# One one-hot of each node block made on ScalarE instead of VectorE in a graph network kernel

### What does this kernel compute?

```python
h = relu(layernorm(x))
# first network, 3 layers
for i in range(3):
    max_val = segment_max(h[src], dst); sum_exp = segment_sum(exp(h[src] - max_val[dst]), dst)
    agg = where(degree > 0, max_val + log(maximum(sum_exp, eps)), 0)
    h = 0.5 * h + 0.5 * relu(layer_norm(concat([h, agg]) @ W_l[i].T + b_l[i]))
x = x + h
# second network
h = relu(layernorm(x))
m = silu(silu(concat([h[src], edge_attr_9, edge_attr_8]) @ W1 + b1) @ W2 + b2) @ W3 + b3
aggregated = segment_sum(m, dst)
u = concat([h, aggregated])
x = x + h + sigmoid(u @ G + gb) * layer_norm(silu(layer_norm(u @ U1 + ub1)) @ U2 + ub2)
```

### Which lines change?

The last pair's VectorE instruction makes only the first window's one-hot (588 elements). The second window's is made by ScalarE: two Squares of (key - column number), each of one tile of edges, behind the evictions with m = 3 and 4, and one Relu of 1 - square / unit^2 behind that with m = 5, which writes the one-hot. TensorE waits for a semaphore of ScalarE ahead of window 21, and the squares lie in a part of a staging buffer.

```diff
@@ -61,6 +61,7 @@
 SLOT_OF = [u % (HOT_SLOTS - 1) if u < PAIRS - 1 else HOT_SLOTS - 1 for u in range(PAIRS)]
 BATCH_AT = BATCH // 2
 TILES = 2 * WT
+SQUARES_AT = 3
 KEY_UNIT = 2.0 ** -10
 NO_DST = 1 << 20
 LAST_OF_BANK = [max(m for m in range(PAIRS) if m % 3 == n) + 1 for n in range(3)]
@@ -222,6 +223,7 @@
                  for t in (carve(2 * BLK // 2 + J * FIRST_COLS // 2 + 1, HOT_COLS * P // 2),
                            stageT[:, :, :].rearrange("p s c -> p (s c)")[:, 0:HOT_COLS * P // 2])]
         over_stage = stage[:, :, :, :].rearrange("p s t f -> p (s t f)")
+        squares = over_stage[:, 0:WT * WCOLS // 2].bitcast(BF16).rearrange("p (c i) -> p c i", i=WT)
         iota_s = over_stage[:, 2 * GT * P - HOT_COLS * P // 2:2 * GT * P].bitcast(BF16).rearrange("p (c n) -> p c n", n=HOT_COLS)
         first_parts = carve(2 * BLK // 2, J * FIRST_COLS // 2 + 1).bitcast(BF16)[:, 0:J * FIRST_COLS]\
             .rearrange("p (a c) -> p a c", a=J)
@@ -781,6 +783,8 @@
                         m = k // 2
                         pe.wait_ge(bank_free, PAIRS * j + (PAIRS + m - 2 if m >= 3 else LAST_OF_BANK[m]))
                         pe.wait_ge(hot_ready, PAIRS * j + m + 1)
+                    if k == WB - 1:
+                        pe.wait_ge(act_hot_ready, j + 2)
                     for i in range(WT):
                         last = pe.matmul(ps[:, bank, 0:WCOLS], hot_b[b][:, :, (k % BATCH) * WT + i], hot_a[:, slot, k % 2, :, i],
                                          start=(i == 0), stop=(i == WT - 1))
@@ -1139,7 +1143,23 @@
                             .then_inc(block_part, 1)
                         act.wait_ge(block_part, PAIRS * j + m + 1)
                         act.sem_inc(bank_free, 1)
-
+                        last_window_hots(j, m)
+
+                def last_window_hots(j, m):
+
+                    if m == SQUARES_AT:
+                        act.wait_ge(act_hot_ready, j + 1)
+                    if SQUARES_AT <= m < SQUARES_AT + WT:
+                        t = m - SQUARES_AT
+                        act.activation(squares[:, :, t], iota_w[:, :, t], ACT.Square, scale=-1.0,
+                                       bias=keyT_a[:, bass.ds(WB * j + WB - 1, 1), t]).then_inc(square_ready, 1)
+                    if m == SQUARES_AT + WT:
+                        act.wait_ge(square_ready, WT * (j + 1))
+                        act.wait_ge(win_counted, WB * j + WSLOTS)
+                        act.activation(hot_a[:, SLOT_OF[PAIRS - 1], 1, :, :], squares, ACT.Relu, scale=-1.0 / KEY_UNIT ** 2,
+                                       bias=ones[:, 0:1]).then_inc(act_hot_ready, 1)
+
+                act.sem_inc(act_hot_ready, 1)
                 exponential(0, first_parts)
                 with act.Fori(0, J // 2) as i:
                     for r in range(2):
@@ -1783,8 +1803,9 @@
 
                 def pair_hots(j, u):
 
-                    keys = keyT_a[:, bass.ds(WB * j + 2 * u, 2), :].unsqueeze(2).to_broadcast([P, 2, WCOLS, WT])
-                    dve.tensor_tensor(hot_a[:, SLOT_OF[u], :, :, :], iota_w[:, :, :].unsqueeze(1).to_broadcast([P, 2, WCOLS, WT]),
+                    n = 2 if u < PAIRS - 1 else 1
+                    keys = keyT_a[:, bass.ds(WB * j + 2 * u, n), :].unsqueeze(2).to_broadcast([P, n, WCOLS, WT])
+                    dve.tensor_tensor(hot_a[:, SLOT_OF[u], 0:n, :, :], iota_w[:, :, :].unsqueeze(1).to_broadcast([P, n, WCOLS, WT]),
                                       keys, ALU.is_equal).then_inc(hot_ready, 1)
 
                 dve.wait_ge(masks_stored, 6 * DMA)
```

### What does the profiler show before the change?

How to read it: one execution, slowest core, us unless ns; L and a number is a source line. 1 busy time by engine, 2 the same in 40 slices (tenths; PEclk the granted TensorE clock), 3 DMA queues, 4 the chain that set the end, 5 groups by cost and what they waited for, 6 DMA issues and landing times.

```text
span 3280.6 us, 60498 instructions
## 1 busy us (share of the span) xinstructions
PE 2868.8 (87%) x18211; PEld 2190.2 (67%) x18211; DVE 1497.4 (46%) x2261; ACT 1473.3 (45%) x2453; POOL 1564.0 (48%) x1663
## 2 busy tenths in 40 slices
PE   4499999949999968989898999999888989899894
PEld 3388888839989965655555566565555556556563
DVE  5999999973435542222222222222222222222227
ACT  2466666632332223444444444444444444444456
POOL 4000000000000007777777777777777777777765
PEclk9999999979999979999999999999999999999995
DMA  3133333329979965777777776777677767677652
GB/s 108 59 152 142 157 137 157 144 111 348 365 303 365 342 230 160 195 194 190 191 190 189 189 195 189 193 190 191 189 195 188 192 187 195 185 196 191 188 163 69
DMA packets 355148, 632.41 MB, mean 193 GB/s; under 512 B 42566, under 2 KB 251017, under 8 KB 336092
## 3 DMA queue, kind: packets, MB, share of 16 engines
q1 hardware_dynamic: 299973, 519.99, 47.8%
q0 software_dynamic: 54128, 110.18, 14.9%
q10 hardware_dynamic: 1001, 1.66, 0.1%
HBM read 391.13 MB, written 240.52 MB: 193 GB/s over the span
## 4 chain that ended last, share of the span: by engine, by line
PE 38%; POOL 30%; DMA 12%; issue 12%; DVE 7%; ACT 1%; POOLq 1%; DVEq 0%; ACTq 0%
POOL arena L632 28%; PE ps L769 17%; DMA arena<-p_tab,m_idx 11%; PE ps L785 8%; PE ps L943 4%; PE ps L962 2%; DVE arena L1787 2%; PE ps L952 2%; PE ps L940 1%; POOL arena L645 1%; PE ps L670 1%; PE ps L817 1%; PE ps L658 0%; POOL arena L573 0%; ACT arena L1137 0%
## 5 line engine op out<-in xcount | busy, mean ns | idle before, releaser
L632 POOL DMA_INDIRECT arena<-p_tab,m_idx x1563 | 1474.9, 944 | 1630.1 <-issue 1591.7
L2009 DVE TENSOR_TENSOR_SCAN arena<-arena,ps 128x512 f32<-128x512 f32 x391 | 500.5, 1280 | 1022.7 <-ACT ps L1260 1022.7
L943 PEld LDWEIGHTS ps<-ident,arena 128*128 128x128 f32 x3126 | 389.8, 196 | 509.8 <-DMA arena<-p_tab,m_idx 408.9
L962 PEld LDWEIGHTS ps<-w_fold,arena 128*128 128x128 f32 x3128 | 564.5, 201 | 205.1 <-issue 205.1
L943 PE MATMUL ps<-ident,arena 128*128 128x128 f32 x3126 | 466.9, 294 | 196.6 <-DMA arena<-p_tab,m_idx 195.4
L1255 ACT ACTIVATE arena<-ps 128x512 f32<-128x512 f32 x391 | 233.4, 597 | 877.5 <-PE ps L943 877.5
L962 PE MATMUL ps<-w_fold,arena 128*128 128x192 f32 x3128 | 602.5, 338 | 0.0
L769 PE MATMUL ps<-arena 128*128 128x195 bf16 (+1 forms) x4802 | 481.0, 248 | 32.2 <-DVE arena L1729 31.6
L769 PEld LDWEIGHTS ps<-arena 128*128 128x128 f16 x4802 | 416.4, 98 | 48.4 <-DVE arena L1729 31.7
L940 PE MATMUL ps<-arena,weights 17*128 17x512 f32 x782 | 440.0, 642 | 1.3 <-issue 1.3
L1137 ACT ACTIVATE arena<-ps 128x588 f16<-128x588 f32 (+1 forms) x539 | 348.1, 646 | 187.2 <-PE ps L785 174.0
(11 more groups left out here) (255 smaller groups left out, 1588.1 us busy)
## 6 DMA issues: line engine op xcount, KB each, us to landing
arena<-count_d SPq DMA_DIRECT2D x98, 1568.0 KB, 8.5
scan_rows<-arena SPq DMA_DIRECT2D x391, 384.0 KB, 3.4
arena<-keep_d SPq DMA_DIRECT2D x391, 256.0 KB, 4.6
count_d<-arena SPq DMA_DIRECT2D x49, 1568.0 KB, 5.2
arena<-p_tab,m_idx POOLq DMA_INDIRECT x1563
arena<-attr_in SPq DMA_DIRECT2D x391, 34.0 KB
p_tab<-ends SPq DMA_DIRECT2D x12, 256.0 KB, 5.4
wide<-hT_d SPq DMA_DIRECT2D x1, 1617.0 KB
```

The lines of the kernel that those rows point to most:

```text
L632: pool.indirect_dma_start(m_rows[:, k, t, :], None, p_tab, bass.IndirectOffsetOnAxis(ap=m_idx[:, k, t:t + 1].bitcast(U32), axis=0))\
L943: last = pe.matmul(x[:, t * P:(t + 1) * P], m_rows[:, k, t, :], ident[:, :], start=False, stop=(t == tiles_of - 1), skip_group_check=True)
L962: last = pe.matmul(m_back[h][:, t * ROW:(t + 1) * ROW], m_scan[:, k % SCAN_RING, e_at:e_at + P], w_fold[:, :], start=True, stop=True)
L2009: dve.tensor_tensor_scan(m_scan[:, k % SCAN_RING, :], m_mask[:, k, :], m_term[k % TERM_RING], before, ALU.mult, ALU.add).then_inc(e1.scan_ ...
```

### How fast was the old version?

| | |
|---|---|
| median of three runs | 3278.91 us (3268.95 to 3291.37) |
| the profiled execution's own time | 3282.34 us |
| its span in the profile | 3280.6 us |
| granted TensorE clock, mean | 0.951 |
| busy: PE, DVE, ACT, POOL | 87%, 46%, 45%, 48% |

### Did it help?

The edit cost 0.71% of the run time.

The changed kernel takes 3307.71 us (median of 19 runs, 3285.39 to 3313.55) against 3278.91 before (19 runs, 3268.54 to 3291.37). The ratio is 1.0071, with a 95% interval of 1.0051 to 1.0091: slower by about 0.7%, where 0.4% faster was forecast.

A forecast was written before the change was run, and what follows sets the result against it. The prediction took VectorE to set the pace of the edge counting, with TensorE following closely. From 3279 us it took 15 us saved on VectorE and added 2 us for ScalarE's passes, giving 3266 us, range 3252 to 3283.

The forecast's parts named there:

- VectorE sets the pace before, and loses 0.31 us a block, 15 us in all: Edge counting: VectorE, busy 100.00 us of 100, bounds the 10.83 us block; 588 elements fewer save 15 us over 49 blocks.
- TensorE's own way round a block (10.47 us) is short enough to follow: Edge counting: TensorE needs 10.83 - 0.36 = 10.47 us against VectorE's new 10.52, so nearly all of the saving arrives.
- The three passes take ScalarE about 1.4 us a block: Edge counting, ScalarE: Squares about 0.42 us each and Relu 0.66, scaled from evictions at 0.84 ns a column.
- ScalarE's row, 9.1 + 1.4 = 10.5 us, just fits the new period: Edge counting: evictions back to back with 0.18 us between need about 9.1 us; with the passes 10.5, just the new period.
- The idle time in which the passes were to fit: ScalarE in a counting block: the first Square has about 0.4 us of idle time to fill, the second 0.60.
- The three pairs of banks take up the delay of the Relu: Edge counting: the Relu delays the next eviction about 0.5 us; banks, nearly 2 us until reused, absorb it; 2 us allowed.
- The strongest way to the other side: Edge counting: at 0.84 us a pass ScalarE's block is 11.6 us, kernel about 3317 us; slower by over 1%: 0.07.
- The margin that all hung on, 10.5 against 10.52 us: Edge counting: ScalarE's forecast block of evictions and passes, 10.5 us, against VectorE's new block of 10.52 us.

### Why was the prediction wrong?

The forecast was 3266 us, in a range of 3252 to 3283; the kernel took 3307.71 us, 0.7% more than before. A block is one of 49 of the counting stage, with eleven evictions on ScalarE; the passes are the two Squares and the Relu that ScalarE got. **The main cause:** the three passes made ScalarE's row of work 10.90 us a block, longer than VectorE's 10.54, so ScalarE took over the pace in all 49 blocks, and with the gaps at the blocks' borders (0.27 us) a block took 11.17 us for 10.83 before. Taking only ScalarE's wait for the end of its own evictions out of the changed kernel (0.18 us, eleven times a block) brought the block to 10.52 us and the counting stage from 548.1 to 515.2 us, while the same edit in the kernel before changed nothing (530.0 for 529.9).

- *VectorE sets the pace before, and loses 0.31 us a block, 15 us in all.* Right, at 0.29 and 13.6 us. With VectorE's shorter instruction alone, and no passes on ScalarE, the block went from 10.83 to 10.54 us, the counting from 529.9 to 516.3 us.
- *TensorE's own way round a block (10.47 us) is short enough to follow.* Right as far as the saving goes, by the same run.
- *The three passes take ScalarE about 1.4 us a block.* This size missed. By the starts of its evictions they take 0.57 + 0.50 + 0.75 = 1.82 us. I had scaled them from evictions, which have no per-partition bias and don't leave out every second element of what they write. A Square of 294 columns took 636 ns for the 420 forecast, the Relu 786 for 660. The Trainium skill (ScalarE: Activation LUTs, What ACT_TABLE_LOAD costs) states 280 ns + 0.833 ns a column with a per-partition bias, an estimate of 525 and 770 ns. The traces agree within 16 ns for the Relu (786) and for a Square that writes its results side by side (541). The Square as it was took 95 ns longer, which is what leaving out every second element costs.
- *ScalarE's row, 9.1 + 1.4 = 10.5 us, just fits the new period.* This is the step that failed: with the passes at their measured size it is 9.08 + 1.82 = 10.90 us, past the 10.54 that VectorE needs. The idle time in which the passes were to fit (0.4 and 0.60 us) held the 0.18 us wait for the eviction's end too, and a Square starts only behind that, 0.24 us after the eviction. To that come gaps: at the border of two blocks the last pair but one and the next block's first pair use the same banks with one pair between, so TensorE waits for the late eviction and ScalarE then for TensorE. That adds (1.07 + 0.83) / 2 - 0.68 = 0.27 us a block by the starts (1.07 and 0.83 us from the small eviction to the next in turn, 0.68 without a gap). 10.90 + 0.27 is the 11.17 measured, as it must be, since all terms are read from the same row of starts.
- *The three pairs of banks take up the delay of the Relu.* Wrong, though less at the Relu than at the border: in 100 us TensorE's matmuls waited for a bank 13 times, 9 of them at a block's border (0.36 us) and 4 behind the eviction that the Relu had delayed (about 0.2 us, every second block). In the kernel before, TensorE waited for no bank in the same 100 us. Banks take up a delay only if the row behind them has time to catch up, and this one had none.
- *The strongest way to the other side (ScalarE becomes the limit, 0.84 us a pass, 3317 us)* is what happened, with 0.61 us a pass. I had given 7% to a kernel slower by over 1%, which it isn't, and 90% to within 1%; so the band of the chances held, while the range, the direction and the pacing engine didn't. The margin that all hung on, 10.5 against 10.52 us, was smaller than the error of my estimate.

The length of the row is not the whole account of what passes can cost: with the same three passes three evictions later the block took 11.64 us, because TensorE then stood once a block, up to 1.0 us, for the Relu's one-hot.

Of the 28.8 us between the medians the counting stage's 18.1 us are the change's. Run times of like groups differ by the same 18.1 to 18.5 us (3269.97 and 3288.06, 3281.94 and 3300.12, 3291.07 and 3309.59). The rest is that ten of 19 runs fell in the highest group after the change and three of 19 before. The two profiles show one thing that parts the groups: a node phase behind the counting whose matmuls ran at a granted clock of 0.50 in the one (3.09 us for fourteen) and 0.93 in the other (1.67), 8.8 us. The change isn't needed for the slow one: the kernel before, with only ScalarE's wait for its own evictions taken out, had 0.50 there too. Of the six profiles of other edits, this one among them, five had 0.50 and one 0.91. Whether the change makes it more frequent stays open.

### What carries over to other kernels?

Before work goes to an engine that looks half idle (65% busy here), count its row from start to start with its own waits, not from busy shares: 0.66 us of eviction held ScalarE for 0.84, so 65% busy was about 84% taken (9.1 of 10.83 us). Where the sum comes as close to the period as here (10.5 against 10.52 us, from sizes that turned out 0.4 us too small), count it as likely that the engine becomes the limit, and first shorten the row: here passing the eviction's own semaphore to TensorE frees 2 us a block, and with it the same change is 0.45% faster than before (0.9932 to 0.9977) in place of 0.7% slower.

### What did the runs show of the hardware?

- An eviction of ScalarE that waits for the end of the one before it starts 0.18 us after it, a Square or Relu 0.21 to 0.27 us after it; an instruction that doesn't wait starts up to 0.14 us before the end (452.92 + 0.64 against 453.42).
- Writing 294 bf16 results with every second element left out cost a ScalarE activation 95 ns (636 against 541).
- Light phases of TensorE run at either of two speeds from one execution to the next. In the node phase behind the counting the granted clock shows it: 0.93 with fourteen matmuls in 1.67 us, 0.50 with 3.09 us, 8.8 us in that phase.
- In the opening node phase the granted clock does not show it. Fourteen matmuls took 3.25 us in four of the eight profiles (the first eviction came at 134.9 us, in one at 135.2) and 1.77 us in the others (120.8 to 121.3), and from 40 to 60 us the clock reads 1.00 in both. So a granted clock of 1.00 is to be checked against the length of the matmuls. The kernel before, then the changed kernel without ScalarE's own waits:

```profile
44.19 3.25 PE L670 MATMUL ps<-weights,stageT 64*128 64x64 f32 x14
```

```profile
40.00:60.00 20.00, 18.90 (x84) 16.02 (x84) 5.66 (x10) 4.55 (x5) 15.55 (x15) 1.00 0.29 79
```

```profile
44.09 1.77 PE L672 MATMUL ps<-weights,stageT 64*128 64x64 f32 x14
```

```profile
40.00:60.00 20.00, 18.87 (x146) 16.90 (x146) 8.10 (x14) 6.38 (x7) 15.55 (x15) 1.00 0.28 78
```

- The two phases together make 14.1 + 8.8 = 22.9 us, 0.7% of the kernel, as much as the change under study. Two profiles of this kernel are to be compared stage by stage.
